# A scan kernel with other due steps, and three of sixteen contractions moved from VectorE to GpSimd

## The chip, the cores and the metric

One NeuronCore of a Trainium2 chip runs the whole program. The time is the device time of one launch in microseconds (us). TensorE (PE) does matmuls, VectorE (DVE) the scans and elementwise work on SBUF and PSUM, ScalarE (ACT) the activation functions, GpSimd (POOL) elementwise work on SBUF only, and SyncE (SP) issues the DMAs. Each engine runs its own list of instructions in order; semaphores tie them together.

## The reference

The input is x, 32 samples of 128 channels x 64 x 22. Layer 0 is a pair of Mamba blocks, one forward and one backward over the 22 positions, whose core is this recurrence, for 256 channels and 16 states:

```python
def step(h, inp):
    dt_l, B_l, C_l, u_l = inp
    dA = jnp.exp(dt_l[:, :, None] * A)
    h = dA * h + (dt_l * u_l)[:, :, None] * B_l[:, None, :]
    y = jnp.einsum('bds,bs->bd', h, C_l)
    return (h, y)
```

A projection, a layer norm and a residual follow. Layer 1 takes the sample as 1408 tokens of 128: an additive attention, in which the score of a pair of tokens is a weighted sum of sixteen tanh(f_i + g_j + b), exponentiated and masked to the tokens behind, and then a mixture of eight experts of which the best two count, each with its residual. The product with C and the sum over states in `step` is what is called the contraction below; its multiplication is the part that the change moves.

## The kernel before

The outer loop runs over samples. `body` is written out for a sample n and called inside `nc.Fori(1, NM)`; two calls stand ahead of the loop and one behind. In one pass the scans of sample n run beside the second part of the attention and the experts of sample n - 1 and the first of sample n, and beside the preparation of the units of this and the next sample.

A sample has six units: three groups of 22, 21 and 21 rows of positions (w = 484 or 462 columns) times two directions. A unit has sixteen steps, since 128 partitions hold 16 channels x 8 states, and a step covers two sets of 8 states (j = 0, 1). So a sample has 96 steps K. For each step:

- "exp": two activations on ScalarE (L824) write exp(dt A) into PSUM, one bank each, four banks in all, so steps K and K+2 share banks. They wait for "con" K-2 (`hc_done`).
- "dbu": one multiplication on GpSimd (L774) makes dt u B in SBUF tile DBU, two buffers. It waits for the scans of K-2.
- "scan": two scans on VectorE (L1151), in place in PSUM.
- "con": one multiplication on VectorE (L1161) of the scanned PSUM with CR (C, repeated over partitions) into the SBUF tile HC, a ring of four (NHC = 4). It waits for the TensorE sum of step K-4.
- "add": one job on TensorE (L968) per two steps sums HC over states into the Y bank. "gate" (L1173) multiplies it by the gate on VectorE.

Each unit is prepared beside the unit before it: "x1" (TensorE, convolution), "x2" (ScalarE tanh), "x3" (VectorE, L1182), "cp1", "cp2", then "dt1" (TensorE), "dt2" and "e" (ScalarE, L859, L860, L865), "l" (ScalarE, logarithm, L871, which needs another function table, so that a table load stands ahead of it and one behind), "sp" and "du" (GpSimd, L781, L788), and "z1" to "z3". "store" writes dt and dt u to HBM, and "load" reads them back repeated over partitions into RR, one load per two steps.

The attention's jobs are "th" (ScalarE tanh, L882, up to 512 columns), "score" (TensorE), "aexp" (ScalarE), "mask" (GpSimd), "sum" (TensorE) and "scale" (VectorE). The experts' are "ms", "x3n", "lgv", "gates", "ex", "exv" (VectorE, L1290), "out", "outc". "o", "st1", "yn", "st2", "xh", "fc", "grc" stand between the two layers.

The order on every engine is made by `plan()` and `arrange()` when the program is built. `plan` adds each job with an engine, a planned duration, a due time counted in scan steps, and the jobs that it follows; `arrange` plays the engines through and lets each take, of the jobs that are ready, the one with the smallest due time. The emitted instructions stand in that order and wait on semaphores for what they need. TensorE's and the preparation's outputs share three PSUM banks, which `arrange` hands out too.

## Time and profile before

| | us |
|---|---|
| median of 3 runs | 14594.33 (14586.7 to 14603.95) |
| the profiled execution's own time | 14594.12 |
| its span, from first to last instruction | 14592.3 |
| mean granted TensorE clock | 0.915 of full speed |
| VectorE busy | 12280.7 |
| TensorE busy (matmuls) | 12037.0 |
| ScalarE busy | 11453.1 |
| GpSimd busy | 8912.5 |

The span holds 32 samples of about 448 us each and a short head and tail. Busy times are sums over the span; idle time of an engine counts only where it is the one that others wait for. In the views of groups, the time behind the bar is how long the engine stood in front of the group's instructions, and whose instruction ended most of that.

### The profile page before, as it was taken

The page shows a single profiled execution, that of the slowest core. Times are in us where ns is not written, and L with a number is a line of the kernel's source. Part 1 is how long each engine was busy: PE and PEld are TensorE (multiplying, and loading weights), DVE is VectorE, ACT ScalarE, POOL GpSimd, SP SyncE. Part 2 cuts the span into 40 slices and gives each one's busy share as a digit, 9 for nine tenths or more (in the row PEclk, how much of TensorE's full clock was granted, in tenths as well). Part 3 has the DMA queues.
Part 4 walks back from the last instruction along what each step waited for, and adds up shares of the span by engine and source line. Part 5 has one row for each costly group of instructions (what it writes and reads, how often), then busy time and mean ns, then how long its engine had stood idle before and what let it go on. Part 6 is the DMA issues. An engine that isn't in the chain of part 4 may idle for free. (4 is left out here: it accounts for less than half of the span.)

```text
span 14592.3 us, 193647 instructions
## 1 busy us (share of the span) xinstructions
PE 12037.0 (82%) x60268; PEld 4924.2 (34%) x60268; DVE 12280.7 (84%) x16437; ACT 11453.1 (78%) x21393; POOL 8912.5 (61%) x5847
## 2 busy tenths in 40 slices
PE   5888888888888888888888888888888888888887
PEld 1333333333333333333333333333333333333333
DVE  7888888888888888888888888888888888888884
ACT  4877878777888778887787877788877878778786
POOL 5666666666666666666666666666666666666663
PEclk8998999999999999999999999999999998999998
DMA  4444444444444444444444444444444444444442
GB/s 135 140 133 133 135 133 138 135 132 136 134 139 135 131 133 135 138 137 134 134 136 133 138 134 134 136 134 139 136 133 133 137 136 138 134 133 136 132 142 62
DMA packets 1102764, 1947.30 MB, mean 133 GB/s; under 512 B 79155, under 2 KB 1080812, under 8 KB 1101678
## 3 DMA queue, kind: packets, MB, share of 16 engines
q1 hardware_dynamic: 1101678, 1933.98, 45.4%
q8 instruction: 540, 8.85, 0.3%
q14 instruction: 546, 4.47, 0.1%
HBM read 1713.50 MB, written 220.21 MB: 133 GB/s over the span
## 5 line engine op out<-in xcount | busy, mean ns | idle before, releaser
L774 POOL TENSOR_TENSOR DBU<-RR,BR 128x924 f32<-128x924 f32 (+1 forms) x3072 | 6698.7, 2184 | 3902.2 <-DVE ps L1151 3117.5
L1151 DVE TENSOR_TENSOR_SCAN ps<-ps,DBU 128x484 f32<-128x484 f32 (+1 forms) x6144 | 6749.1, 1129 | 1322.5 <-ACT ps L824 1078.0
L882 ACT ACTIVATE THS<-GR,FC 128x512 f32<-128x512 f32 (+6 forms) x10752 | 5800.5, 597 | 244.3 <-PE ps L1016 130.6
L824 ACT ACTIVATE ps<-RR,aneg 128x484 f32<-128x484 f32 (+1 forms) x6144 | 3850.4, 643 | 1600.5 <-DVE HC L1161 1059.8
L1016 PE MATMUL ps<-THS,w2b 128*32 128x512 f32 (+8 forms) x21504 | 2682.9, 532 | 1099.0 <-ACT THS L882 1024.3
L1161 DVE TENSOR_TENSOR HC<-ps,CR 128x924 f32<-128x924 f32 (+1 forms) x3072 | 3478.6, 1133 | 86.7 <-PE ps L968 8.4
L968 PE MATMUL ps<-HC,sel 128*32 128x484 f32 (+1 forms) x12288 | 2904.6, 604 | 184.3 <-DVE HC L1161 184.1
L980 PE MATMUL ps<-XP,w_conv 128*128 128x462 f32 (+1 forms) x3088 | 1454.2, 616 | 79.2 <-DVE G L1195 38.7
L1016 PEld LDWEIGHTS ps<-THS,w2b 128*32 128x32 f32 x21504 | 541.1, 111 | 2502.2 <-ACT THS L882 1810.5
L968 PEld LDWEIGHTS ps<-HC,sel 128*32 128x32 f32 x12288 | 687.3, 115 | 1969.1 <-issue 1415.1
L1092 PE MATMUL ps<-ew,X3T 128*128 128x512 f32 x1408 | 819.9, 669 | 118.7 <-DVE PR L1290 37.4
L980 PEld LDWEIGHTS ps<-XP,w_conv 128*128 128x128 f32 x3088 | 603.6, 204 | 883.6 <-issue 722.1
L781 POOL TENSOR_TENSOR DT<-DT,SP 128x462 f32<-128x462 f32 (+1 forms) x386 | 449.2, 1181 | 450.4 <-ACT SP L871 450.4
L1030 PE MATMUL ps<-XH,EX 128*128 128x129 f32 x4224 | 614.6, 301 | 99.5 <-POOL EX L799 54.6
L1106 PE MATMUL ps<-ident,PR 128*128 128x128 f32 x5632 | 686.4, 275 | 0.0
L841 ACT ACTIVATE TH<-ps 128x462 f32<-128x462 f32 (+1 forms) x772 | 423.6, 549 | 319.1 <-PE ps L981 215.8
L1106 PEld LDWEIGHTS ps<-ident,PR 128*128 128x128 f32 x5632 | 657.2, 192 | 0.0
L1030 PEld LDWEIGHTS ps<-XH,EX 128*128 128x128 f32 x4224 | 554.0, 209 | 247.6 <-issue 137.4
L1041 PE MATMUL ps<-w_fo,G 128*128 128x128 f32 x2816 | 415.8, 317 | 243.2 <-issue 204.3
L890 ACT ACTIVATE EX<-ps,b2c 128x512 f32<-128x512 f32 (+3 forms) x672 | 393.4, 585 | 273.2 <-PE ps L1016 268.8
L987 PE MATMUL ps<-XP,w_z 128*128 128x462 f32 (+1 forms) x772 | 465.5, 692 | 141.6 <-ACT DT L860 84.8
L1290 DVE TENSOR_TENSOR PR<-ps,LP 128x512 f32<-128x512 f32 x704 | 475.3, 679 | 48.4 <-PE ps L1092 39.6
(132 smaller groups left out, 10695.7 us busy)
## 6 DMA issues: line engine op xcount, KB each, us to landing
RR<-hand SPq DMA_DIRECT2D x4096, 231.0 KB
RR<-hand SPq DMA_DIRECT2D x2056, 242.0 KB
BR<-hand_bc SPq DMA_DIRECT2D x256, 231.0 KB
CR<-hand_bc SPq DMA_DIRECT2D x256, 231.0 KB
hand<-DT SPq DMA_DIRECT2D x128, 462.0 KB, 4.6
hand<-SP SPq DMA_DIRECT2D x128, 462.0 KB, 7.0
BR<-hand_bc SPq DMA_DIRECT2D x130, 242.0 KB
CR<-hand_bc SPq DMA_DIRECT2D x130, 242.0 KB
```

What stands on the lines that cost most here:

```text
L774: pool.tensor_tensor(DBU[:, K % 2, :, 0:w], RR[:, K // 2 % 2, 1, g % 2, 0:w].unsqueeze(1).broadcast_to([P, NSH, w]), BR[:, u % 2, :, 0:w], ...
L824: act.activation(ps[:, DA_BANK + K % 2 * NSH + j, 0:w], RR[:, K // 2 % 2, 0, g % 2, 0:w], ACT.Exp, scale=aneg[:, d, HALF * hb + 2 * t + pa ...
L882: act.activation(THS[:, t % RING, 0:width(p, q)], GR[:, start_of(p, q):edges(p)[1]], ACT.Tanh, bias=FC[:, 16 * kt + 4 * q + r:16 * kt + 4 ...
L968: last = pe.matmul(ps[32 * t:32 * t + 32, Y_BANK, 0:w], sel[:, par, :], HC[:, (2 * b + i) % NHC, j, 0:w], start=False, stop=(2 * r + i) % ...
L980: pe.matmul(o, w_conv[:, d, t, h * P:(h + 1) * P], taken(d, c, t), start=(t == 0), stop=False)
L1016: pe.matmul(ps[32 * q:32 * q + 32, S, at:at + L], w2b[:, r, :], THS[:, (t + q) % RING, 0:L], start=(r == 0), stop=(r == 3), skip_group_che ...
L1030: last = pe.matmul(ps[:, A, 0:P + 1], EX[:, at:at + P], XH[:, kt, :], start=(kt == 0), stop=(kt == it))
L1092: pe.matmul(ps[:, A, 0:4 * P], X3T[:, k * P:(k + 1) * P], ew[:, 4 * e:4 * e + 4, :].rearrange("p e n -> p (e n)"), start=True, stop=True). ...
L1106: pe.matmul(o, PR[:, e, :], ident[:, :], start=False, stop=False)
L1151: dve.tensor_tensor_scan(a, a, DBU[:, K % 2, j, 0:w], 0.0, ALU.mult, ALU.add).then_inc(scan_done, 1)
L1161: dve.tensor_tensor(HC[:, K % NHC, :, 0:w], ps[:, DA_BANK + K % 2 * NSH:DA_BANK + K % 2 * NSH + NSH, 0:w], CR[:, u % 2, :, 0:w], ALU.mult) ...
L1290: dve.tensor_tensor(PR[:, 4 * e:4 * e + 4, :], ps[:, bank_of[("ex", m, k, e)], 0:4 * P].rearrange("p (e n) -> p e n", e=4), LP[:, k, 4 * e ...
```

## The change

`on_pool(K)` names the steps 4, 9 and 14 of each unit. In these the two scans write to HC in SBUF instead of in place in PSUM, and the multiplication with CR is done by GpSimd, in place in HC, counted by a new semaphore `hp_done`. The scans of such a step wait for the sum of step K-4, since they write HC; the exponentials of step K+2 wait for the scans of K and no longer for the contraction. TensorE's sums, and the loads of C, wait for the count of both semaphores. The duration that `plan` is told for the moved job is 2.2, and its due time K + 1.3. Apart from that, due times are altered throughout: of x1 to x3, cp, dt, the gates, the loads (1.28 steps later), the tails of layer 1, the spans over which the tanh are spread, and the experts.

```diff
+        def on_pool(K):
+
+            g = K % NG
+            return g % 5 == 4
...
-                            add(("exp", K, j), "act", 0.58, K - 1.0 + 0.3 * j, K >= 2 and ("con", K - 2) or None,
+                            add(("exp", K, j), "act", 0.58, K - 1.0 + 0.3 * j, K >= 2 and (("scan", K - 2, 1) if on_pool(K - 2) else ("con", K - 2)) or None,
...
-                        add(("con", K), "dve", 1.07, K + 0.8, ("scan", K, 1), u and g == 0 and ("cl", u) or None, K and ("con", K - 1) or None,
+                        add(("con", K), *(("pool", 2.2, K + 1.3) if on_pool(K) else ("dve", 1.07, K + 0.8)), ("scan", K, 1),
...
-                        add(("dt2", u, h), "act", 1.1, at + 7.6 + h, ("dt1", u, h), h and ("dt2", u, 0) or None,
+                        add(("dt2", u, h), "act", 1.1, at + 8.34 + h, ("dt1", u, h), h and ("dt2", u, 0) or None,
...
-                            add(("load", j, k), "sp", 1.7, 2 * j - 3 + 0.3 * k, j > 2 and not (first and j == NG // 2 * UNITS) and ("load", j - 1, k) or None,
+                            add(("load", j, k), "sp", 1.7, 2 * j - 1.72 + 0.3 * k, j > 2 and not (first and j == NG // 2 * UNITS) and ("load", j - 1, k) or None,
...
-                spans = [(0, 6, 1, True), (7, 50, 2, True), (55, 64, 0, False), (71, 95, 1, False)]
+                spans = [(4, 8, 1, True), (11, 54, 2, True), (55, 66, 0, False), (73, 103, 1, False)]
...
-                    at = {1: 10, 2: 54, 0: 70}[b]
+                    at = {1: 16, 2: 50, 0: 78}[b]
...
+                        if what == "con":
+                            K = key[1]
...
+                            pool.wait_ge(scan_done, NSH * (K + 1))
...
+                            pool.tensor_tensor(HC[:, K % NHC, :, 0:w], HC[:, K % NHC, :, 0:w], CR[:, u % 2, :, 0:w], ALU.mult).then_inc(hp_done, 1)
...
-                                act.wait_ge(hc_done, K - 1)
+                                act.wait_ge(*((scan_done, NSH * (K - 1)) if on_pool(K - 2) else contracted(K - 2)))
...
-                            dve.tensor_tensor_scan(a, a, DBU[:, K % 2, j, 0:w], 0.0, ALU.mult, ALU.add).then_inc(scan_done, 1)
+                            if on_pool(K) and K >= NHC and j == 0:
+                                dve.wait_ge(y_sum, (K - NHC) // 2 + 1)
+                            dve.tensor_tensor_scan(HC[:, K % NHC, j, 0:w] if on_pool(K) else a, a, DBU[:, K % 2, j, 0:w], 0.0, ALU.mult,
+                                                   ALU.add).then_inc(scan_done, 1)
```

The first place is in the loop's body, steps 31 to 44, on GpSimd. The products are DBU<-RR,BR, the moved contraction is HC<-HC,CR, and YN and rs belong to the layer norm. Before:

```order
L774 TENSOR_TENSOR DBU<-RR,BR 128x968 x2
L774 TENSOR_TENSOR DBU<-RR,BR 128x2x462 x12
L733 TENSOR_TENSOR YN<-OB,lnw 128x384
L805 TENSOR_TENSOR rs<-va,mhalf 128x3
```

In the change:

```order
L801 TENSOR_TENSOR DBU<-RR,BR 128x968
L818 TENSOR_TENSOR HC<-HC,CR 128x968
L801 TENSOR_TENSOR DBU<-RR,BR 128x2x462 x6
L818 TENSOR_TENSOR HC<-HC,CR 128x2x462
L801 TENSOR_TENSOR DBU<-RR,BR 128x2x462 x5
L760 TENSOR_TENSOR YN<-OB,lnw 128x384
L818 TENSOR_TENSOR HC<-HC,CR 128x2x462
L842 TENSOR_TENSOR rs<-va,mhalf 128x3
```

The contraction of step 30 stands ahead of the product of step 32, that of step 36 between the products of steps 37 and 38, and that of step 41 ahead of the product of step 43, behind a product with the norm's weights.

On VectorE the same steps, 34 to 38, read so before (a scan is printed as SCALAR_TENSOR_TENSOR ps<-ps,DBU, a contraction as HC<-ps,CR, x3 as XC<-TH,ps):

```order
L1151 SCALAR_TENSOR_TENSOR ps<-ps,DBU 128x462 x2
L1161 TENSOR_TENSOR HC<-ps,CR 128x2x462
L1151 SCALAR_TENSOR_TENSOR ps<-ps,DBU 128x462 x2
L1182 SCALAR_TENSOR_TENSOR XC<-TH,ps 128x462
L1161 TENSOR_TENSOR HC<-ps,CR 128x2x462
L1151 SCALAR_TENSOR_TENSOR ps<-ps,DBU 128x462 x2
L1161 TENSOR_TENSOR HC<-ps,CR 128x2x462
L1151 SCALAR_TENSOR_TENSOR ps<-ps,DBU 128x462 x2
L1161 TENSOR_TENSOR HC<-ps,CR 128x2x462
L1182 SCALAR_TENSOR_TENSOR XC<-TH,ps 128x462
L1151 SCALAR_TENSOR_TENSOR ps<-ps,DBU 128x462 x2
```

In the change:

```order
L1191 SCALAR_TENSOR_TENSOR ps<-ps,DBU 128x462 x2
L1202 TENSOR_TENSOR HC<-ps,CR 128x2x462
L1191 SCALAR_TENSOR_TENSOR ps<-ps,DBU 128x462 x2
L1223 SCALAR_TENSOR_TENSOR XC<-TH,ps 128x462
L1202 TENSOR_TENSOR HC<-ps,CR 128x2x462
L1191 SCALAR_TENSOR_TENSOR HC<-ps,DBU 128x462 x2
L1191 SCALAR_TENSOR_TENSOR ps<-ps,DBU 128x462 x2
L1202 TENSOR_TENSOR HC<-ps,CR 128x2x462
L1191 SCALAR_TENSOR_TENSOR ps<-ps,DBU 128x462 x2
```

The contraction of step 36 is gone, its scans write HC, and between them and the scans of step 38 stand only the scans and the contraction of step 37.

The second place is on ScalarE near the end of the loop's body, at step 90, where the last unit's dt work stands. Exponentials of the scan are ps<-RR,aneg, tanh THS<-GR,FC, and SP<-SP behind a table load is the logarithm. Before:

```order
L882 ACTIVATE THS<-GR,FC 128x416
L865 ACTIVATE SP<-SP 128x484
L859 ACTIVATE SP<-ps 128x484
L860 ACTIVATE DT<-ps 128x484
L882 ACTIVATE THS<-GR,FC 128x512
L865 ACTIVATE SP<-SP 128x484
L871 ACT_TABLE_LOAD
L871 ACTIVATE SP<-SP 128x484 x2
L882 ACT_TABLE_LOAD
L882 ACTIVATE THS<-GR,FC 128x480
L824 ACTIVATE ps<-RR,aneg 128x462
```

In the change:

```order
L861 ACTIVATE ps<-RR,aneg 128x462 x2
L919 ACTIVATE THS<-GR,FC 128x480
L919 ACTIVATE THS<-GR,FC 128x448
L919 ACTIVATE THS<-GR,FC 128x416
L896 ACTIVATE SP<-ps 128x484
L897 ACTIVATE DT<-ps 128x484
L902 ACTIVATE SP<-SP 128x484
L908 ACT_TABLE_LOAD
L908 ACTIVATE SP<-SP 128x484 x2
L861 ACT_TABLE_LOAD
L861 ACTIVATE ps<-RR,aneg 128x462 x4
```

The first half of dt2 has gone up ahead of this piece, three tanh stand between two pairs of exponentials and the second half, and no tanh stands between the halves any more. At the very end of the body the last exponential of the scan was followed by three tanh and one attention exponential; now by an attention exponential, twelve tanh and another.

## Rows read from the trace of the kernel before

**Rows 1.** The page, part 1: busy time, share of the span, count.

```profile
span 14592.3 us, 193647 instructions
PE 12037.0 (82%) x60268; PEld 4924.2 (34%) x60268; DVE 12280.7 (84%) x16437; ACT 11453.1 (78%) x21393; POOL 8912.5 (61%) x5847
```

**Rows 2.** Windows, one sample, eight steps each: window, length, busy times, clock, DMA.

```profile
9921.06:9958.09 37.03, 35.40 (x198) 19.61 (x199) 31.69 (x51) 25.22 (x59) 25.02 (x18) 0.93 0.42 112
9958.09:9998.66 40.57, 31.73 (x128) 9.29 (x126) 35.92 (x58) 37.91 (x63) 28.97 (x22) 0.83 0.47 152
9998.66:10030.17 31.51, 30.09 (x147) 11.38 (x146) 31.34 (x35) 27.10 (x46) 18.47 (x9) 1.00 0.47 132
10030.17:10068.76 38.59, 32.03 (x166) 12.31 (x166) 29.29 (x31) 36.33 (x63) 21.16 (x14) 0.96 0.53 156
10068.76:10096.90 28.14, 23.58 (x130) 7.99 (x124) 27.42 (x27) 28.14 (x49) 18.31 (x9) 1.00 0.50 132
10096.90:10137.39 40.49, 30.99 (x152) 11.22 (x151) 31.32 (x48) 38.15 (x73) 25.40 (x19) 0.83 0.50 152
10137.39:10170.01 32.62, 29.23 (x189) 14.84 (x189) 31.13 (x51) 20.23 (x49) 24.04 (x20) 1.00 0.47 126
10170.01:10209.90 39.89, 31.85 (x180) 13.35 (x178) 36.44 (x47) 33.84 (x75) 25.81 (x19) 0.96 0.43 139
10209.90:10247.00 37.10, 36.62 (x199) 21.06 (x196) 36.27 (x68) 15.66 (x35) 23.82 (x17) 1.00 0.40 109
10247.00:10290.74 43.74, 33.37 (x130) 12.01 (x128) 34.61 (x43) 33.31 (x58) 27.43 (x20) 0.84 0.38 123
10290.74:10320.10 29.36, 27.55 (x142) 10.57 (x141) 28.59 (x31) 27.71 (x49) 17.06 (x9) 1.00 0.49 146
10320.10:10368.74 48.64, 30.48 (x145) 9.15 (x143) 29.18 (x35) 33.57 (x62) 22.78 (x16) 0.81 0.49 144
sum 447.68, PE 372.92 PEld 152.79 DVE 383.20 ACT 357.19 POOL 278.26; mean PE 31.08 PEld 12.73 DVE 31.93 ACT 29.77 POOL 23.19
```

**Rows 3.** Groups by line: operation, count, busy, mean ns, idle before, releasers.

```profile
L1151 DVE TENSOR_TENSOR_SCAN ps<-ps,DBU 128x484 f32<-128x484 f32 (+1 forms) x6144 | 6749.1, 1129 | 1322.5 <-ACT ps L824 1078.0 <-POOL DBU L774 236.0
L774 POOL TENSOR_TENSOR DBU<-RR,BR 128x924 f32<-128x924 f32 (+1 forms) x3072 | 6698.7, 2184 | 3902.2 <-DVE ps L1151 3117.5 <-DMA RR<-hand 499.8 <-issue 253.6
...
L824 ACT ACTIVATE ps<-RR,aneg 128x484 f32<-128x484 f32 (+1 forms) x6144 | 3850.4, 643 | 1600.5 <-DVE HC L1161 1059.8 <-issue 344.3 <-DMA RR<-hand 177.1
...
L1161 DVE TENSOR_TENSOR HC<-ps,CR 128x924 f32<-128x924 f32 (+1 forms) x3072 | 3478.6, 1133 | 86.7 <-PE ps L968 8.4
...
L781 POOL TENSOR_TENSOR DT<-DT,SP 128x462 f32<-128x462 f32 (+1 forms) x386 | 449.2, 1181 | 450.4 <-ACT SP L871 450.4
```

**Rows 4.** One line, L774: durations in ns (least, median, longest), starts, forms.

```profile
L774 POOL TENSOR_TENSOR DBU<-RR,BR x3072: 2127/2161/2797, 97.0 to 14384.5; 128x924 f32<-128x924 f32 x128, 128x968 f32<-128x968 f32 x64
```

**Rows 5.** Timeline of VectorE, steps 34 and 35: start, length, operation, idle before.

```profile
10075.80 2.13 DVE L1151 TENSOR_TENSOR_SCAN ps<-ps,DBU 128x462 f32<-128x462 f32 x2
...
10079.00 2.13 DVE L1151 TENSOR_TENSOR_SCAN ps<-ps,DBU 128x462 f32<-128x462 f32 x2
10081.04 0.62 DVE L1182 SCALAR_TENSOR_TENSOR XC<-TH,ps 128x462 f32<-128x462 f32 x1
```

**Rows 6.** Timeline of GpSimd in the same stretch.

```profile
10078.07 2.15 POOL L774 TENSOR_TENSOR DBU<-RR,BR 128x924 f32<-128x924 f32 x1 [1.10 <-DVE ps L1151]
```

**Rows 7.** Timeline of VectorE, where it stood for exponentials (steps 28 and 90).

```profile
10053.02 2.30 DVE L1151 TENSOR_TENSOR_SCAN ps<-ps,DBU 128x484 f32<-128x484 f32 x2 [7.95 <-ACT ps L824]
...
10335.84 1.13 DVE L1151 TENSOR_TENSOR_SCAN ps<-ps,DBU 128x462 f32<-128x462 f32 x1 [7.70 <-ACT ps L824]
```

**Rows 8.** Timeline of ScalarE ahead of the first of these.

```profile
10044.79 1.28 ACT L871 ACT_TABLE_LOAD   x1
...
10049.21 3.16 ACT L882 ACTIVATE THS<-GR,FC 128x512 f32<-128x512 f32 x5
```

**Rows 9.** Timeline of ScalarE at the turn of the loop.

```profile
10367.96 1.84 ACT L824 ACTIVATE ps<-RR,aneg 128x484 f32<-128x484 f32 x3 [12.35 <-issue]
```

More of the change, by code:

```diff
@@ L186, in unit, with pools, contracted, alike @@
             return c, d, SEQ[c] * V
+        def on_pool(K):
+            g = K % NG
+            return g % 5 == 4
+        def pools(K):
+            return sum(on_pool(k) for k in range(K + 1))
+        def contracted(K):
+            return (hp_done, pools(K)) if on_pool(K) else (hc_done, K + 1 - pools(K))
+        def alike(K):
+            k = K - 1
+            while k >= 0 and on_pool(k) != on_pool(K):
+                k -= 1
+            return ("con", k) if k >= 0 else None
         def place(g):
@@ L459, in plan @@
                         for j in range(NSH):
-                            add(("exp", K, j), "act", 0.58, K - 1.0 + 0.3 * j, K >= 2 and ("con", K - 2) or None,
-                                fresh and ("load", K // 2, 0) or None, j == 1 and ("exp", K, 0) or None)
+                            add(("exp", K, j), "act", 0.58, K - 1.0 + 0.3 * j, K >= 2 and (("scan", K - 2, 1) if on_pool(K - 2) else ("con", K - 2)) or None,
+                                fresh and ("load", K // 2, 0) or None, ("exp", K, 0) if j else K and ("exp", K - 1, 1) or None)
                         add(("dbu", K), "pool", 2.15, K - 0.5, K >= 2 and ("scan", K - 2, 1) or None, K and ("dbu", K - 1) or None,
@@ L465, in plan @@
                             add(("scan", K, j), "dve", 1.07, K + 0.3 * j, ("exp", K, j), ("dbu", K),
-                                j == 1 and ("scan", K, 0) or None)
-                        add(("con", K), "dve", 1.07, K + 0.8, ("scan", K, 1), u and g == 0 and ("cl", u) or None, K and ("con", K - 1) or None,
+                                on_pool(K) and K >= NHC and ("add", (K - NHC) // 2) or None,
+                                ("scan", K, 0) if j else K and ("scan", K - 1, 1) or None)
+                        add(("con", K), *(("pool", 2.2, K + 1.3) if on_pool(K) else ("dve", 1.07, K + 0.8)), ("scan", K, 1),
+                            u and g == 0 and ("cl", u) or None,
+                            alike(K),
                             K >= NHC and ("add", (K - NHC) // 2) or None)
@@ L472, in plan @@
                             half = r % (HALF // 2) == 0
-                            add(("add", b), "pe", 1.6 + 0.95 * half, 2 * b + 1.9, ("con", 2 * b + 1),
+                            add(("add", b), "pe", 1.6 + 0.95 * half, 2 * b + 1.8, ("con", 2 * b + 1), ("con", 2 * b),
                                 half and b and ("gate", (b - 1) // (HALF // 2)) or None, b and ("add", b - 1) or None)
@@ L532, in plan @@
                     nt = len(BLOCKS[b])
-                    at = {2: 0, 0: 40, 1: 65}[b]
-                    late = {2: 0, 0: 12, 1: 0}[b]
+                    at = {2: -1, 0: 40, 1: 63}[b]
+                    late = {2: -3, 0: 11, 1: 0}[b]
                     add(("o", i), "pe", 1.1 * nt, at + 0.5, b < 2 and ("gate", 3 + 4 * b) or None, i and ("o", i - 1) or None, frees=("oc", i))
@@ L669, in _ @@
                             if not first and u >= 2:
-                                sp.wait_ge(hc_done, NG * (u - 2) + 1)
+                                sp.wait_ge(*contracted(NG * (u - 2)))
                             sp.dma_start(hand_bc[u % 2, :, 0:w], CP[RANK:CPN, 0:w]).then_inc(st_bc, 16)
@@ L676, in _ @@
                             if not first and u >= 2:
-                                sp.wait_ge(dbu_done if what == "bl" else hc_done, NG * (u - 1))
+                                if what == "bl":
+                                    sp.wait_ge(dbu_done, NG * (u - 1))
+                                else:
+                                    sp.wait_ge(hc_done, NG * (u - 1) - pools(NG * (u - 1) - 1))
+                                    sp.wait_ge(hp_done, pools(NG * (u - 1) - 1))
                             for j in range(NSH):
@@ L963, in _ @@
                                           skip_group_check=True)
-                            pe.wait_ge(hc_done, 2 * b + 2)
+                            for K in (2 * b, 2 * b + 1):
+                                pe.wait_ge(*contracted(K))
                             for j in range(NSH):
```

24 lines of the change are left out of this document (15 added, 9 removed).

## The prediction

> **What bounds the kernel now.** I read the page's busy times first, then one sample cut into stretches, then the groups of instructions with their idle time, and last the timeline of a few places. The page [rows 1] shows no engine that is full: VectorE 84%, TensorE 82%, ScalarE 78%, GpSimd 61%. TensorE's figure is of pipelined matmuls and I give it less weight. The cut of one sample into twelve stretches of eight scan steps [rows 2] says why no engine is full: the engine that is nearly full changes from stretch to stretch. In steps 16 to 23 VectorE is busy 31.34 of 31.51 us. In steps 24 to 31 ScalarE is busy 36.33 of 38.59 and VectorE only 29.29; in steps 40 to 47 it is ScalarE 38.15 of 40.49. If I take in each stretch the busiest of VectorE, ScalarE and GpSimd, I get 31.69, 37.91, 31.34, 36.33, 28.14, 38.15, 31.13, 36.44, 36.27, 34.61, 28.59 and 33.57, together 404.2 us. The sample takes 447.7. So 43.5 us are in no engine's busy time; about 12 of them are the turn of the loop, where ScalarE stands for 12.35 us [rows 9], the rest are hand-overs and bursts.
>
> The bursts can be seen one by one. At 10053 us VectorE has stood 7.95 us for an exponential [rows 7], because ScalarE had its dt work, a table load, a logarithm and five tanh in a row ahead of it [rows 8]; at 10336 us it stood 7.70 us for the same reason in the last unit [rows 7]. Over the run VectorE waits 1078 us for exponentials in front of scans, and 236 us for GpSimd's products [rows 3].
>
> Where VectorE is the bound, its pace is plain [rows 5]: a pair of scans takes 2.13 us and the next pair starts 3.20 us after it, the contraction being between, so a step costs 3.2 us and whatever small operation stands there (0.62 for x3). GpSimd starts the product for step K+2 0.1 us after the scans of step K end, needs 2.15 us, and had stood 1.10 us for those scans [rows 5, 6].
>
> **Part one: three contractions of sixteen leave VectorE.** Per unit of 16 steps these are steps 4, 9 and 14, so 18 per sample. VectorE loses 18 x 1.13 = 20.4 us of 383.2 [rows 2, 3]. GpSimd has never run this contraction in the trace. Its nearest row is its own product on the same 924 elements, mean 2.18 us, from 2.13 to 2.80 [rows 3, 4]; there one input is broadcast, here both are full, and DT+SP, with two full inputs of 462 elements, takes 1.18 us, which scales to the same 2.2. I take 2.2; 18 of them are 39.6 us, and GpSimd goes from 278 to 318 of 448 us. The scans of these steps write to SBUF. No row shows such a scan; the contraction, which reads PSUM and writes SBUF, does 924 elements in 1.13 us and shows no penalty for it, so I take 0, with 0.1 us either way on 36 scans (3.6 us a sample) as the ends. The scan now waits for the TensorE sum of four steps before, which the contraction waited for: 2.1 us earlier. Four steps last 13 us or more, and all 3072 contractions together stood only 8.4 us for it [rows 3]; I cost it at 0. In return ScalarE may start the exponential of step K+2 when scan K ends, a contraction earlier, which helps where it stands for the contraction (1060 us in all [rows 3]).
>
> What the move puts on the path is GpSimd's queue. In every one of the 18 places the contraction of K stands ahead of the product of K+2 (the order rows of the section on the change show steps 36 and 41). Both need scan K, so the product ends 0.1 + 2.2 + 2.2 = 4.5 us after scan K. VectorE meanwhile has scans and contraction of K+1, 3.25 us, and then wants it. So VectorE would stand 1.25 us, and the 1.13 us saved is gone, unless other VectorE work lies between. I went through the 18 places in the order: in twelve there is 1 to 4 us of other work (x3 at 0.6, expert products at 0.7, statistics, gates of the experts), and nothing is lost. In six, steps 14, 36, 46, 68, 78 and 84, there is none or one small operation. That is 6 x 1.25 = 7.5 us at most, of which some falls in stretches where ScalarE is later anyway (steps 46 and 84); I take 4 us a sample, ends 0 and 7.5.
>
> **Part two: the due steps.** They change no work, only its place. I counted each engine's operations between the same scan steps in both orders and multiplied by the durations of the trace. ScalarE's changes per stretch of eight steps are -1.1, -6.1, +3.1, -5.1, -0.3, -0.8, +9.1, -4.2, +5.2, -3.9, +4.9 and -1.0 us. GpSimd's, with the contractions in, are +1.8, +2.9, +4.2, +4.4, +2.2, +3.9, -4.7, +11.3, +1.7, +3.3, +4.2 and +4.4. VectorE, with the contractions out, ends at 32.1, 28.8, 30.8, 30.9, 26.3, 28.5, 26.9, 36.1, 36.5, 28.1, 30.7 and 28.2. Added to [rows 2], the busiest of the three becomes 32.1, 31.9, 30.8, 31.2, 27.8, 37.4, 29.3, 37.1, 36.5, 30.7, 32.6 and 32.6, together 390.0: 14.2 less than the 404.2 of before. The gain is in steps 8 to 15 (6.0), 24 to 31 (5.1) and 72 to 79 (3.9), which were ScalarE's or stood behind its bursts; steps 80 to 87 lose 4.0, because tanh work moves in. Steps 40 to 47 hardly change, and steps 56 to 71 stay with VectorE and GpSimd.
>
> I keep the 43.5 us outside the busiest engine as they are. Two things could move them. The burst at the logarithm of the last unit shrinks: ScalarE had eleven operations and two table loads between two exponentials, and now has three tanh fewer there, with exponentials put between the rest [rows 7, 8], as the order rows show. But the sample's end has twelve tanh and two exponentials after the last step's exponential, where it had three and one, about 4.5 us more in front of the last sum and the turn [rows 9]. I let the two cancel.
>
> On SyncE's queue the loads still come as one pair per two steps; their due time, 1.28 steps later, only lets a store, a load of B or C or an output go ahead of one here and there. GpSimd already stands 499.8 us for them in all [rows 3], 16 us a sample. I cost this at 0, with 2 us a sample either way.
>
> **The sum.** Per sample -14.2 + 4 = -10.2 us; 32 samples: -326 us. Against the profiled execution's 14594.1 us (span 14592.3, and 0.2 us from the median of the runs) that is 14268, say 14270 us.
>
> **A rule that speaks against the move.** GpSimd ran its product in 2.13 us at best and 2.18 on average while VectorE was busy 84% of the time, so the two hardly disturb each other now [rows 1, 3, 4]. The Trainium skill, Perfetto Trace Analysis, section Optimizing Scalar/DVE Operations, warns that GpSimd and VectorE share an SBUF read port, so that moving work between them may not help. The Trainium skill, SBUF — State Buffer, section Who interferes with whom, narrows that to VectorE instructions with two SBUF inputs or in a two-port mode; the scans and contractions here read one input from PSUM, and by it nothing is lost. The first page alone would make it a rival.
>
> **The rivals.** *GpSimd's queue takes the place (slower).* If the cover in the twelve places is not there at run time, because the small operations stand elsewhere than between scan K and scan K+2 or are waited for themselves, each of the 18 places costs 1.25 + about 0.1 against 1.13 saved, and if the contraction takes the product's longest 2.80 us [rows 4] it costs 0.6 more: 18 x 0.25 to 18 x 0.85, 4.5 to 15 us a sample. With the due steps bringing nothing this gives 14740 us, up to 15080. It decides from the point where the other work between is under 0.1 us in most places. For it: GpSimd now has 37 us of work in steps 56 to 63, the most of any. Against it: it stands 1.10 us between products even at VectorE's fastest pace [rows 6].
> *ScalarE holds the pace (same).* If the exponentials stay late, what VectorE saves becomes waiting and the tanh only change place: 14594 within 30 us. For it: 1078 us of waiting for exponentials against 236 for products [rows 3]. Against it: in seven of the twelve stretches of before VectorE is on top [rows 2].
> *All of it counts (much faster).* If VectorE's 20.4 us come off whole and the bursts shrink as the stretches suggest: 20.4 x 32 = 653, so 13940 us.
> *The port.* If each scan beside a GpSimd contraction were held for it, up to 2.2 us in each of 18 places against 20.4 saved and 14.2 less busiest time: 39.6 - 10.2 = 29 us a sample at worst, half of it 14.7, so 15060 us. The row of GpSimd's product speaks against it [rows 4].
>
> **How the numbers follow.** Forecast 14270, own range 14080 to 14450 (due steps worth 60% to 130% of the count, short places 0 to 7.5 us, scans 3.6 us either way): 0.65. All counts: 0.13. Same: 0.07. Queue: 0.12. Port: 0.03. The range runs from 13950, just above the one rival, to 14620, just past no change, and leaves out the slower ones and half the tail of the much faster. Faster by over 0.2% (29 us, about what runs of this kernel can tell) 0.78, within it 0.07, slower 0.15.
>
> **What would show it.** Right: VectorE's busy time falls by about 650 us; the contraction on GpSimd shows 576 times at 2.2 us; GpSimd's busy time rises by 1250 us; the sample takes 437 us; VectorE's waiting for GpSimd's products grows from 236 us to some 400 and its waiting for exponentials falls below 1078. Wrong: the products are waited for over 800 us (the queue), the waiting for exponentials rises by what VectorE saved (ScalarE), scans or contractions are longer than 1.13 and 2.2 us (the port, or SBUF as a target), or steps 56 to 71 take over 80 us, where they took 77.

## The result, and the profile after

| | before | changed |
|---|---|---|
| median, us | 14596.11 (14586.7 to 14603.95, 4 runs) | 14723.67 (14713.91 to 14731.13, 4 runs) |
| ratio | | 1.0087 (95% interval 1.007 to 1.0105) |

The changed kernel is 0.9% slower; 2.2% faster was forecast. The page's busy times answer to [rows 1].

```profile
span 14729.4 us, 195183 instructions
PE 12133.2 (82%) x60268; PEld 5099.3 (35%) x60268; DVE 11858.1 (81%) x15861; ACT 11464.3 (78%) x21393; POOL 10118.2 (69%) x6423
```

VectorE lost 423 us of work and GpSimd gained 1206, so the move was made. The groups of instructions answer to [rows 3]; the first and the last are the scans in place and the scans into HC.

```profile
L1191 DVE TENSOR_TENSOR_SCAN ps<-ps,DBU 128x462 f32<-128x462 f32 (+1 forms) x4992 | 5456.2, 1127 | 1302.4 <-POOL DBU L801 731.8
...
L1202 DVE TENSOR_TENSOR HC<-ps,CR 128x924 f32<-128x924 f32 (+1 forms) x2496 | 2827.0, 1133 | 66.5
...
L818 POOL TENSOR_TENSOR HC<-HC,CR 128x924 f32<-128x924 f32 (+1 forms) x576 | 1255.7, 2180 | 564.8 <-DVE HC L1191 543.5
...
L1191 DVE TENSOR_TENSOR_SCAN HC<-ps,DBU 128x462 f32<-128x462 f32 (+1 forms) x1152 | 1263.1, 1120 | 134.4 <-PE ps L1006 120.0
```

The contraction on GpSimd takes 2180 ns, and a scan that writes SBUF takes 1120 ns, no more than one in place. The moved operations were priced right, so the loss is in waiting above all. GpSimd stands 565 us with such a contraction at the head of its list. VectorE's waits (total, times, longest):

```profile
DVE ps L1191 <- POOL DBU L801: 731.8, 427, 32.8
DVE ps L1191 <- ACT ps L861: 565.4, 293, 8.0
DVE T L1265 <- PE ps L1088: 384.3, 94, 9.2
DVE rc L1247 <- PE ps L1068: 365.9, 166, 43.5
...
DVE HC L1191 <- PE ps L1006: 120.0, 78, 3.1
```

Waiting for products rose from 236 to 732 us and waiting for exponentials fell from 1078 to 565 [rows 3]. The other three lines shown, 870 us, are all for TensorE. The same cut of a sample as in [rows 2]:

```profile
10011.49:10050.12 38.63, 35.59 (x177) 17.44 (x175) 31.95 (x50) 23.56 (x57) 26.07 (x18) 0.90 0.41 109
10050.12:10085.71 35.59, 29.03 (x124) 10.36 (x126) 30.94 (x46) 33.43 (x57) 30.63 (x22) 0.95 0.52 163
10085.71:10118.61 32.90, 21.31 (x104) 5.45 (x100) 31.90 (x37) 26.82 (x46) 24.34 (x13) 0.84 0.44 129
10118.61:10161.51 42.90, 38.84 (x209) 16.95 (x210) 32.80 (x37) 37.54 (x66) 24.87 (x16) 1.00 0.45 129
...
10259.01:10301.06 42.05, 36.35 (x180) 17.00 (x179) 35.60 (x57) 32.57 (x66) 34.94 (x29) 0.88 0.44 135
10301.06:10350.02 48.96, 44.31 (x253) 24.70 (x253) 36.80 (x66) 22.24 (x53) 27.36 (x19) 0.90 0.32 88
10350.02:10388.08 38.06, 31.88 (x122) 10.28 (x121) 28.32 (x36) 32.84 (x56) 27.75 (x20) 0.91 0.48 139
...
10422.43:10468.63 46.20, 31.53 (x171) 14.18 (x171) 28.36 (x35) 31.79 (x58) 28.65 (x18) 0.83 0.47 145
sum 457.14, PE 377.95 PEld 159.24 DVE 370.28 ACT 357.94 POOL 315.67; mean PE 31.50 PEld 13.27 DVE 30.86 ACT 29.83 POOL 26.31
```

Steps 8 to 15 and 72 to 79 gained 5 to 6 us, as the due steps should give. Steps 64 to 71 went from 37.10 to 48.96 us and steps 24 to 31 from 38.59 to 42.90. In both TensorE is the busiest engine now, 44.31 and 38.84 us; in steps 64 to 71 it was so before as well, by 0.35 us over VectorE [rows 2]. One sample is noisy at its turn, so the table below takes the mean of 28 samples, worked out from the start times of the scans, for the kernels that the argument needs (us for each eight steps, and the sample).

| | 0 | 8 | 16 | 24 | 32 | 40 | 48 | 56 | 64 | 72 | 80 | 88 | sum |
|---|---|---|---|---|---|---|---|---|---|---|---|---|---|
| before | 36.8 | 40.4 | 31.5 | 39.2 | 27.9 | 40.3 | 32.9 | 40.6 | 37.3 | 44.7 | 29.4 | 47.7 | 448.8 |
| changed | 39.7 | 33.8 | 33.5 | 43.1 | 27.1 | 38.5 | 32.5 | 42.0 | 48.0 | 36.5 | 33.5 | 45.2 | 453.3 |
| e1_due_only | 40.0 | 37.0 | 32.9 | 37.0 | 27.0 | 39.4 | 32.4 | 41.0 | 38.6 | 36.4 | 33.6 | 45.8 | 441.0 |
| v1_due_cut | 39.9 | 36.2 | 32.1 | 36.8 | 26.3 | 39.4 | 32.5 | 40.7 | 38.7 | 36.3 | 32.8 | 45.9 | 437.7 |
| k4_place_68 | 39.8 | 36.9 | 32.9 | 36.9 | 27.0 | 39.4 | 32.2 | 41.1 | 47.9 | 35.8 | 33.8 | 46.2 | 449.9 |
| m1_one_number_short | 39.6 | 32.5 | 32.2 | 42.4 | 26.7 | 39.1 | 32.4 | 40.7 | 41.3 | 37.7 | 32.8 | 45.5 | 443.0 |

### The profile page after: what moved, and what is told of

Same layout as the page of the kernel before. It is cut to its first block and busy times, and to the rows that moved or that the text cites. A ratio compares the mean times of both kernels' runs of the same rounds, so it can differ in the third digit from the quotient of the medians.

```text
span 14729.4 us, 195183 instructions
## 1 busy us (share of the span) xinstructions
PE 12133.2 (82%) x60268; PEld 5099.3 (35%) x60268; DVE 11858.1 (81%) x15861; ACT 11464.3 (78%) x21393; POOL 10118.2 (69%) x6423
## 5 line engine op out<-in xcount | busy, mean ns | idle before, releaser
L1191 DVE TENSOR_TENSOR_SCAN ps<-ps,DBU 128x462 f32<-128x462 f32 (+1 forms) x4992 | 5456.2, 1127 | 1302.4 <-POOL DBU L801 731.8
L919 ACT ACTIVATE THS<-GR,FC 128x512 f32<-128x512 f32 (+6 forms) x10752 | 5704.1, 597 | 448.4 <-PE ps L1054 405.5
L1006 PE MATMUL ps<-HC,sel 128*32 128x484 f32 (+1 forms) x12288 | 3160.0, 643 | 513.6 <-DVE HC L1202 399.4
L1054 PE MATMUL ps<-THS,w2b 128*32 128x512 f32 (+8 forms) x21504 | 2829.1, 526 | 677.1 <-ACT THS L919 581.3
L1202 DVE TENSOR_TENSOR HC<-ps,CR 128x924 f32<-128x924 f32 (+1 forms) x2496 | 2827.0, 1133 | 66.5
L1006 PEld LDWEIGHTS ps<-HC,sel 128*32 128x32 f32 x12288 | 803.8, 121 | 2436.2 <-issue 1810.9
L818 POOL TENSOR_TENSOR HC<-HC,CR 128x924 f32<-128x924 f32 (+1 forms) x576 | 1255.7, 2180 | 564.8 <-DVE HC L1191 543.5
L1191 DVE TENSOR_TENSOR_SCAN HC<-ps,DBU 128x462 f32<-128x462 f32 (+1 forms) x1152 | 1263.1, 1120 | 134.4 <-PE ps L1006 120.0
L1054 PEld LDWEIGHTS ps<-THS,w2b 128*32 128x32 f32 x21504 | 660.9, 113 | 2047.8 <-ACT THS L919 1176.1
L999 PE MATMUL ps<-XC,diag 128*128 128x462 f32 (+1 forms) x768 | 476.0, 707 | 160.9 <-DVE G L1214 160.9
```

Of the source, the lines that this page charges most:

```text
L818: pool.tensor_tensor(HC[:, K % NHC, :, 0:w], HC[:, K % NHC, :, 0:w], CR[:, u % 2, :, 0:w], ALU.mult).then_inc(hp_done, 1)
L919: act.activation(THS[:, t % RING, 0:width(p, q)], GR[:, start_of(p, q):edges(p)[1]], ACT.Tanh, bias=FC[:, 16 * kt + 4 * q + r:16 * kt + 4 ...
L1006: last = pe.matmul(ps[32 * t:32 * t + 32, Y_BANK, 0:w], sel[:, par, :], HC[:, (2 * b + i) % NHC, j, 0:w], start=False, stop=(2 * r + i) % ...
L1054: pe.matmul(ps[32 * q:32 * q + 32, S, at:at + L], w2b[:, r, :], THS[:, (t + q) % RING, 0:L], start=(r == 0), stop=(r == 3), skip_group_che ...
L1191: dve.tensor_tensor_scan(HC[:, K % NHC, j, 0:w] if on_pool(K) else a, a, DBU[:, K % 2, j, 0:w], 0.0, ALU.mult, ALU.add).then_inc(scan_done, 1)
L1202: dve.tensor_tensor(HC[:, K % NHC, :, 0:w], ps[:, DA_BANK + K % 2 * NSH:DA_BANK + K % 2 * NSH + NSH, 0:w], CR[:, u % 2, :, 0:w], ALU.mult) ...
```

## The two parts apart

**e1_due_only** takes every due step of the change and leaves the contractions on VectorE. **e2_move_only** is the changed kernel with the due steps of before. In both the planner makes the order of all engines anew.

```diff
 # e1_due_only
-add(("con", K), *(("pool", 2.2, K + 1.3) if on_pool(K) else ("dve", 1.07, K + 0.8)), ("scan", K, 1),
+add(("con", K), "dve", 1.07, K + 0.8, ("scan", K, 1), ...
 # e2_move_only
-at = {2: -1, 0: 40, 1: 63}[b]
+at = {2: 0, 0: 40, 1: 65}[b]
 ...
```

> The kernel before with all the new due steps, and every contraction still on VectorE. Theory one (the new due steps put jobs where VectorE stands for them: the norm's yn, the sum's scale, and the 19 us between the scans of steps 67 and 68): this kernel has that loss and VectorE's 20 us of contractions per sample as well, so 14850 to 15000 us. Theory two (the queue of GpSimd, contraction ahead of product, costs what the move saves): the due steps are worth the 14.2 us of busiest time that were counted, so about 14200 to 14400 us.

> The changed kernel with all due steps of before, so the move of three contractions alone (its own due time K + 1.3 kept). Theory one: the move is good by itself, 12 of 18 places covered, so about 14300 to 14450 us. Theory two: the products are waited for in front of scans by 700 us or more as in the change, and the time is 14600 to 14800 us.

Measured: e1 0.9839 (0.9823 to 0.9856), e2 0.9942 (0.9925 to 0.9959). Each part alone is a gain, the two together a loss: on top of the due steps the move costs 2.5 points. VectorE's waits in e1:

```profile
DVE ps L1151 <- POOL DBU L774: 427.4, 165, 32.3
DVE ps L1151 <- ACT ps L824: 406.2, 282, 7.7
```

So the shorter wait for exponentials is the due steps' doing (1078 to 406 us), and of the longer wait for products 191 us are theirs and 304 came with the move.

## What VectorE's time is worth

Both kernels keep their order and do the 18 contractions on VectorE over 8 columns only, in the order of before (v0) and of e1 (v1). They leave out the products with C for the other columns.

```diff
+v = 8 if g % 5 == 4 else w
-dve.tensor_tensor(HC[:, K % NHC, :, 0:w], ps[..., 0:w], CR[:, u % 2, :, 0:w], ...
+dve.tensor_tensor(HC[:, K % NHC, :, 0:v], ps[..., 0:v], CR[:, u % 2, :, 0:v], ...
```

> The kernel before, in its own order; the contractions of steps 4, 9 and 14 of each unit stay on VectorE but do 8 columns of each set (this leaves part of the result out). It takes some 1.0 us from VectorE at each of the places from which the change takes 1.13, and adds nothing to GpSimd, so it measures what VectorE's time is worth by itself. In full: 18 x 1.0 x 32 = 576 us, ratio 0.960. By the count of the prediction, with each stretch held by its busiest engine, VectorE's saving counts only in the seven stretches in which it is on top: some 0.975. If VectorE's time is worth nothing where the exponentials or products come next anyway: 0.995 to 1.0.

> The kernel with the due steps alone (0.984), its order kept; the same 18 contractions cut to 8 columns on VectorE (part of the result is left out). VectorE's saving in full: 0.944. In half: 0.964. Nothing: 0.980 to 0.984. The hypothesis that the changed kernel's loss is its two causes and nothing comes from VectorE wants over 0.975; the prediction's count of stretches wants 0.960.

Measured: v0 0.9936 (0.9919 to 0.9952), v1 0.9797 (0.978 to 0.9813), against 1 and 0.9839 with the contractions whole. VectorE's busy time per sample falls from 383.3 to 367.7 us in v0, and the sample by 4.0 us; in v1 by 16.5 and 3.4. By the traces a quarter of the freed time, or a fifth, reaches the end; by the ratios (0.64 and 0.42 points, 2.9 and 1.9 us a sample) it is a fifth and an eighth. Where the rest goes is in VectorE's waits of v0:

```profile
DVE ps L1151 <- ACT ps L824: 1196.5, 493, 9.4
DVE ps L1151 <- POOL DBU L774: 241.4, 140, 33.0
DVE rc L1207 <- PE ps L1030: 216.7, 85, 48.6
DVE T L1225 <- PE ps L1050: 162.4, 94, 8.1
```

Exponentials are waited for 118 us longer than in [rows 3], and most of what is left goes into waits for TensorE and for other outputs of ScalarE. The move has some 0.4 to 0.6% to win, not the 4.5% of 18 x 1.13 us. e2, which makes the move on the due steps of before, has just that, 0.6%.

## What the place on GpSimd costs

These keep e1's order on all engines and move contractions by hand on GpSimd's list, so that nothing else is planned anew. h1 puts all 18 behind the product of step K+1, h2 behind that of K+2.

```diff
+order["dve"].remove(("con", K))
+at = order["pool"].index(("dbu", min(K + 1, STEPS - 1))) + 1    # h2: K + 2
+order["pool"].insert(at, ("con", K))
```

> The order that the new due steps give without the move (that of e1_due_only, 14358 us) on every engine, and the 18 contractions put over to GpSimd by hand, each behind the product of K+1, so ahead of that of K+2; nothing else is moved. Theory three (the move is harmless or good, and the change lost because planning with it gave another order everywhere): at or below 14358 us, down to 14100. Theory two (GpSimd's queue): above 14358 by 100 us or more, towards the 14724 of the change.

> As the run before, with each contraction one place further back on GpSimd, behind the product of K+2. Theory two: clearly faster than contraction first, by 100 us or more. Theory three: within 80 us of it, and under 14358.

Measured: h1 1.0386 (1.0369 to 1.0404), h2 1.0115 (1.0097 to 1.0132). In a fixed order the move costs h1 5.5 points. h2 has the same contractions and the same wait of their scans for the sum of step K-4, and with one product more ahead of each contraction it wins back 2.7 of them, so about half of h1's loss is the place in GpSimd's list. No run takes the wait for the sum away by itself. Three sets of six moved as in h1, named by their steps in the sample, tell which places:

```diff
-            return K % STEPS in (...)
+            return K % STEPS in (25, 30, 46, 62, 73, 89)    # k1, other VectorE work between
+            return K % STEPS in (9, 20, 36, 78, 84, 94)     # k2, none between
+            return K % STEPS in (4, 14, 41, 52, 57, 68)     # k3, other GpSimd jobs behind it
```

> The order of e1_due_only (0.984 of the kernel before) with six contractions of a sample put over by hand, contraction first, at steps 25, 30, 46, 62, 73 and 89. There GpSimd's order has nothing between the products of K+1 and K+2, and VectorE has other work of 0.7 us and more between scan K and scan K+2. If the step of the prediction on covered places is right: 6 x 1.1 x 32 = 210 us less than e1, about 0.970 of before. If a place costs more than the product's lateness: 0.984 or above.

> The same at steps 9, 20, 36, 78, 84 and 94, where GpSimd has nothing between and VectorE little or nothing (0 to 0.7 us). By the prediction's price (1.25 us lost against 1.13 saved) within 0.3% of e1: 0.982 to 0.988 of before.

> The same at steps 4, 14, 41, 52, 57 and 68, where other GpSimd jobs (rs, xh, mask, x3n, ow) stand behind the contraction and ahead of the product of K+2. If these are what h1_move_by_hand_cf lost (jobs held behind a contraction that waits for its scans, and TensorE and then VectorE behind them): most of its 26 us a sample, 1.02 to 1.035 of before. If the loss is spread evenly over all 18 places: about 1.002.

Measured: k1 0.9885 (0.9868 to 0.9901), k2 0.9877 (0.9861 to 0.9894), k3 1.0321 (1.0303 to 1.0338). Places with VectorE work between and places without cost the same, some 0.4 points for six. The six with a mask, rs, xh, x3n or an output row behind the contraction cost 4.8. (Step 94 in k2 has two masks behind it too, so it is not every such job that costs.) Of these, one and two alone, the set in `on_pool` being (68,) and (4, 57):

> The due steps' order with one contraction a sample moved to GpSimd by hand, that of step 68, behind the product of step 69; rs-0, mask-1, x3n-1 and the like stand behind it. The six places of this kind cost 4.8% together, 22 us a sample, and the stretch of steps 64 to 71 showed 8.8 of them. If the cost is that place's own: 0.984 to about 1.00 (7 to 9 us a sample). If the six add up only together, since each shifts the next: under 0.99.

> As the last, with the contractions of steps 4 and 57 alone. Their stretches showed 4.4 us each: 0.984 to about 1.003. If most of the cost comes with step 68, under 0.99.

Measured: k4 1.0022 (1.0011 to 1.0034), k5 1.0016 (1.0007 to 1.0026). In k4 one contraction a sample, 2.2 us long, costs 1.8 points, as much as the two of k5; its stretch goes from 38.6 to 47.9 us. Windows of that stretch in e1 (first three) and in k4, cut at the same places of the program: the start of scan 64, the end of the sum of steps 64 and 65, the start of the next sum, and the start of scan 72.

```profile
10062.29:10081.61 19.32, 19.22 (x133) 11.67 (x132) 19.03 (x32) 13.13 (x34) 10.60 (x7) 1.00 0.40 108
10081.61:10088.44 6.83, 6.83 (x61) 5.44 (x63) 5.39 (x8) 2.88 (x9) 5.00 (x3) 1.00 0.57 168
10088.44:10101.88 13.44, 13.44 (x59) 5.21 (x52) 11.36 (x26) 5.13 (x10) 8.93 (x8) 0.87 0.28 72
```

```profile
10227.59:10246.91 19.32, 19.23 (x132) 11.60 (x131) 15.78 (x20) 13.13 (x34) 8.61 (x4) 1.00 0.40 107
10246.91:10262.03 15.12, 11.13 (x60) 8.51 (x63) 7.68 (x18) 2.87 (x9) 8.97 (x6) 0.61 0.29 80
10262.03:10276.36 14.33, 14.33 (x59) 6.09 (x51) 11.42 (x27) 5.29 (x10) 8.92 (x8) 0.82 0.22 64
```

The first part takes 19.32 us in both. The second takes 15.12 in place of 6.83 for the same work on TensorE, 60 matmuls to 61: they are busy 11.13 in place of 6.83 us, and stand 4 us. The timelines of k4, VectorE, GpSimd and TensorE, show the chain.

```profile
10247.06 1.12 DVE L1193 TENSOR_TENSOR_SCAN HC<-ps,DBU 128x462 f32<-128x462 f32 x1 [3.44 <-PE ps L1008]
...
10256.39 0.16 DVE L1249 TENSOR_SCALAR rc<-ps 128x1 f32<-128x1 f32 x1 [3.32 <-PE ps L1070]
...
10262.05 1.12 DVE L1267 SCALAR_TENSOR_TENSOR T<-YN,rs,ps 128x128 f32<-128x128 f32 x4 [3.89 <-PE ps L1090]
```

```profile
10251.12 2.14 POOL L820 TENSOR_TENSOR HC<-HC,CR 128x924 f32<-128x924 f32 x1 [6.42 <-DVE HC L1193]
10253.22 1.26 POOL L762 TENSOR_TENSOR YN<-OB,lnw 128x512 f32<-128x512 f32 x1
10254.44 0.45 POOL L838 TENSOR_TENSOR EX<-EX,above 128x128 f32<-128x128 f32 x1
```

```profile
10248.86 0.46 PE L1144 MATMUL ps<-ident,T 128*128 128x128 f32 x2 [1.95 <-DVE PR L1333]
...
10255.15 1.20 PE L1070 MATMUL ps<-XH,EX 128*128 128x129 f32 x4 [2.04 <-POOL EX L838]
...
10258.88 0.80 PE L1089 MATMUL ps<-ident,XB 128*128 128x128 f32 x2
```

Scan 68 now waits for the sum of steps 64 and 65, which in e1 only the contraction needed: VectorE stands 3.44 us. GpSimd stands 6.42 us with the contraction at its head, and behind it are the layer norm's product and a mask that were ready; in e1 they ran in that time. VectorE waits for what comes of these, 3.32 and 3.89 us (0 and 1.45 in e1). The Trainium skill, TensorE: Matmul & The Clock Gate, section What's actually happening, has the array run at 1.2 or 2.4 GHz according to how busy it has been; the trace agrees, with 0.61 behind the two waits and 1.00 where there was none.

## Which of it is in the changed kernel

In the changed kernel's GpSimd list a product follows directly on 15 of the 18 contractions, in h1 on 11. Five kernels change one thing each in the changed kernel, or undo one. e3, s1 and s2 are planned anew, so the order changes in other places as well; e4 leaves out the products with C for all but 8 columns.

```diff
 # e3_product_first (the product of K+2 goes ahead of the contraction)
-*(("pool", 2.2, K + 1.3) if on_pool(K) ...
+*(("pool", 2.2, K + 1.7) if on_pool(K) ...
 # s2_duration
+*(("pool", 2.3, K + 1.3) if on_pool(K) ...
 # e4_short_contraction
-pool.tensor_tensor(HC[:, K % NHC, :, 0:w], HC[:, K % NHC, :, 0:w], CR[:, u % 2, :, 0:w], ...
+pool.tensor_tensor(HC[:, K % NHC, :, 0:8], HC[:, K % NHC, :, 0:8], CR[:, u % 2, :, 0:8], ...
 # s1_one_number (due step of the tail of group 1: o, st1, yn, st2, xh, fc)
-at = {2: -1, 0: 40, 1: 63}[b]
+at = {2: -1, 0: 40, 1: 65}[b]
 # x1_log_ahead
+order["act"].remove(("exp", 29, 0))
+order["act"].insert(order["act"].index(("l", 2)) + 1, ("exp", 29, 0))
```

> The changed kernel with the moved contraction due at K + 1.7 and not K + 1.3, so that GpSimd makes the product of step K+2 ahead of the contraction of step K. Theory two: VectorE's waiting for products falls from 732 us to under 350, and the time from 14724 to about 14400 us. Theory one: waiting moves to TensorE's sums and the places of the norm stay, 14650 to 14750 us. As the order comes out anew everywhere, 1% either way would tell neither.

> The changed kernel, same order on every engine, but GpSimd's contraction covers 8 columns of each set and not 462 or 484, some 0.2 us in place of 2.2; the products with C are left out for the other columns. Theory two: the time falls by what the queue costs, 18 x 1.2 us a sample, to about 14050 us, and the waiting for products to under 300 us. Theory one: it falls by less than 200 us, since VectorE stands for the norm and for TensorE at the same places.

> The changed kernel with one due number of before put back, the start of the last block's norm (65 in place of 63). In the order it puts the norm's yn and statistics behind the scans of step 69, and a score and a sum ahead of xt on TensorE; the order up to step 65 is untouched. If the 19 us between the scans of steps 67 and 68 are the order's doing alone: steps 64 to 71 come down from 48 to about 39 us, and the time by 250 to 300 us, to about 14440. If the waiting only moves on, less than 100 us.

> The changed kernel with the planned duration of the moved contraction 2.3 in place of 2.2, which changes no instruction, only the order that planning gives. Theory three: a change without any meaning moves the time by up to 1% either way, 14580 to 14870 us. Against it: the time stays within 40 us of 14724.

> The order of the changed kernel on every engine, with one exponential of step 29 in the loop's body moved behind unit 2's logarithm on ScalarE. In the change that exponential waits for the contraction of step 27 and the logarithm, the start of the next unit's data, waits behind it, 5 us later than in e1. If the chain from logarithm over store and load to the first product of unit 2 sets steps 24 to 31: they fall from 43 to 39 or 40 us and the time by about 100 us, to 1.001 of before. If not: no change, or slower, since step 29 starts later.

| | ratio | 95% interval |
|---|---|---|
| e3_product_first | 0.995 | 0.9932 to 0.9968 |
| e4_short_contraction | 0.993 | 0.9914 to 0.9947 |
| s1_one_number | 0.998 | 0.997 to 0.9989 |
| s2_duration | 1.0098 | 1.0081 to 1.0115 |
| x1_log_ahead | 1.0112 | 1.0095 to 1.0129 |

The time of the contraction on GpSimd (223 ns in e4) accounts for 1.6 points, one due step for 1.1 (s1). Both gave back less than was expected, and in e4 products are still waited for 515 us. The other order that s2's planned duration makes costs no more than the noise. e3 is 1.4 points below the change, but not in the way that was expected: products are waited for 545 us and not under 350, and most of its gain is in steps 24 to 31 (43.1 to 35.7 us), in an order that differs all over, so it does not tell what the product's place alone is worth. x1 does not settle why steps 24 to 31 are long: it brings unit 2's logarithm forward by only 1.6 us, and the stretch falls from 43.1 to 42.3. What the one number does is seen in VectorE's timeline of the changed kernel, and in TensorE's:

```profile
10321.28 0.35 DVE L1249 SCALAR_TENSOR_TENSOR T<-ps,rc,T 128x128 f32<-128x128 f32 x1
10327.39 1.12 DVE L1265 SCALAR_TENSOR_TENSOR T<-YN,rs,ps 128x128 f32<-128x128 f32 x4 [5.76 <-PE ps L1088]
...
10332.96 2.13 DVE L1191 TENSOR_TENSOR_SCAN HC<-ps,DBU 128x462 f32<-128x462 f32 x2 [3.06 <-PE ps L1006]
```

```profile
10323.38 0.49 PE L1087 MATMUL ps<-ident,XB 128*128 128x128 f32 x2
...
10325.46 0.48 PE L1088 MATMUL ps<-lnb,ones 1*128 1x128 f32 x2
10325.87 0.59 PE L1087 MATMUL ps<-ident,XB 128*128 128x128 f32 x2
10326.40 0.79 PE L1088 MATMUL ps<-lnb,ones 1*128 1x128 f32 x2
10327.12 0.64 PE L1054 MATMUL ps<-THS,w2b 128*32 128x128 f32 x8
10327.68 1.91 PE L999 MATMUL ps<-XC,diag 128*128 128x462 f32 x2
10329.52 2.52 PE L1006 MATMUL ps<-HC,sel 128*32 128x462 f32 x6
```

"xt" of group 1 (L1087 and L1088, small matmuls whose result "yn" takes) stands ahead of the sum of steps 64 and 65 (L1006) on TensorE, and "yn" (L1265) ahead of scan 68 on VectorE. The scan waits for the sum, so VectorE stands 5.76 us for the one and 3.06 for the other; 18.85 us pass between the scans of 67 and 68. Within it TensorE's clock falls: a pair of matmuls of "xt" (L1088) goes from 0.48 to 0.79 us. With 65 the scan goes first, 12.46 us pass, and that stretch has a granted clock of 1.00 where the changed kernel has 0.82. e1 has the number 63 as well; its scan 68 needs no sum and is planned ahead of "yn".

## Do the two causes add up, and is there a version that wins?

m1 is s1 and e4 in one, m2 is s1 and e3 in one.

> The changed kernel with the tail's due 65 in place of 63 and GpSimd's contraction 8 columns long (part of the result is left out). Alone they gave back 1.07% and 1.57%. If they are separate causes they add: 1.0087 - 0.0264 = 0.982, where the due steps alone (0.984) less VectorE's worth of 0.4% give 0.980; so between 0.979 and 0.985 says that these two are the whole loss. Above 0.990: they overlap, as both would be seen in the same stretch (steps 64 to 71), and something else is left to find.

> The changed kernel with the tail's due 65 and the contraction planned due 0.4 steps later, so that the product goes ahead of it on GpSimd. The later due alone gave 0.995, 65 alone 0.998, against 1.0087 as changed. If they add: 0.984, level with the due steps alone and no better, since VectorE's freed time is worth 0.4%. If both act through the same stretch (steps 64 to 71): 0.992 to 0.995. Under 0.981 would be a kernel that beats both, and would speak against the reading that the move has nothing to give.

Measured: m1 0.9892 (0.9875 to 0.991), between the two answers that were expected, and m2 0.9967 (0.9954 to 0.998). They don't add: 2.0 points together against 2.6 apart. Both act in steps 64 to 71: there s1 takes off 6.6 us a sample, e4 2.8, and m1 6.7. m1 stays 1.0 point above v1_due_cut (0.9797), which has nearly the same work on VectorE and none of it on GpSimd. By the table that is steps 24 to 31 (+5.6 us) and 64 to 71 (+2.6), less 3.7 in steps 8 to 15. In steps 24 to 31 of m1 TensorE is busy 39.6 of 42.4 us in the mean of 28 samples (at full clock in the one sample read), where v1 has 34.9 of 36.8: the replanned order puts more of TensorE's work there. The traces show one more thing in that stretch, the start of the table load ahead of unit 2's logarithm. These two lines are of the changed kernel and of e1, where scan 24 starts at 10118.61 and 9885.01 us:

```profile
10137.66 1.28 ACT L908 ACT_TABLE_LOAD   x1
```

```profile
9893.45 1.28 ACT L871 ACT_TABLE_LOAD   x1
```

The load comes 19.0 us behind scan 24 in the changed kernel and 8.4 in e1. Over 28 samples it comes 17.0 to 19.0 us behind in the changed kernel, s1, s2, e4, x1 and m1, and the stretch takes 42.3 to 43.2 us; it comes 8.4 to 10.0 behind in e1, v1, e3, m2, the h and the k kernels, and the stretch takes 35.4 to 38.2. So the long stretch belongs to the order that planning gave, and not to the move as such, since the h and k kernels have the move without it. Whether the late logarithm or TensorE's work makes it long is a reading; no run puts either back alone, and it stays open. Keeping the move and mending both places gives m2, better than before by 0.3% and behind the due steps alone. The fastest kernel that does all the work is e1_due_only, 0.9839.

## Why the prediction was wrong

**The prices of the operations held.** 2.18 us for the contraction (2.2), 1120 ns for the scans into SBUF, GpSimd +1206 (+1250).

**The count of the busiest engines held too.** I forecast 390.0 us for the sum over stretches; the 28 samples give 390.9. The due steps alone take it from 404.7 to 398.2, and the sample fell by 7.8 us, somewhat more.

**The step that failed is "I keep the 43.5 us outside the busiest engine as they are."** They became 453.3 - 390.9 = 62.4. A list of stretches with the busiest engine in each has room in it only if the saved time isn't waited away, and v0 shows that it is: the same count gives that kernel -8.6 us a sample and it got -4.0. So the 20.4 us of VectorE, which I let count wherever it was on top, were worth 2 to 4. The rest of the growth is in what the next three steps left out, and in the part of steps 24 to 31 that stays open.

**"In twelve ... nothing is lost" failed.** k1 should have gained 6 x 1.13 us over e1 by it and lost 1.5 (2.1 by the ratios). k2, with six places like my short ones, lost 1.8 us, somewhat more than the 7.5 - 6.8 = 0.7 of my upper end. By v0 and v1 VectorE's time in six places is worth about 1 us and not 6.8, so there was little for the cover to save. The larger miss is what I looked at: only the product of K+2 behind the contraction. k4's timeline shows the cost come from the other jobs queued on GpSimd, for which TensorE and then VectorE wait; k3 and k5 are at places of the same kind.

**The wait for the sum of four steps before, "I cost it at 0", failed.** Judged by the contraction's 8.4 us [rows 3] it was slack. But the scan stands a contraction earlier, and what was on VectorE between scan 67 and scan 68 could no longer be passed. The moved scans stand 120 us for sums, and in k4 it is the first link of a chain of 9 us a sample. What it costs by itself no run shows.

**"I give it less weight", of TensorE, failed.** [rows 2] had it at 36.62 of 37.10 us in steps 64 to 71, above VectorE; there a late input is paid in full, and again in the clock. It was on top in steps 0 to 7 too, 35.40 us against VectorE's 31.69. My list of the busiest engines left it out. With it the changed kernel's sum is 404.3 us against 408.8 before: 4.5 us less, not 14.

**The rivals.** The queue rival's 14740 is near the 14724 by luck: its price was the product's wait alone, and it had the due steps bring nothing, where they brought 1.6%. Its sign, over 800 us, did not come (732). The sign that did was steps 56 to 71, 90.0 us where over 80 was named. ScalarE's rival is out for the change as a whole, with exponentials waited for 565 us, but what it said of the move, that VectorE's saving becomes waiting, is most of what v0 showed. The port did not touch the scans; what it did is below. VectorE's busy time fell by 423 us and not by 650: scans and contractions lost 681, and other operations took more.

## What to carry to other kernels

Before work is moved off the busiest engine, make it shorter where it is: that one run tells about what the move can bring, here some 0.5% for 4% of VectorE's time. Then ask of the new place not how long the operation takes, but how long it will stand at the head of an in-order list, and who needs what is queued behind it. A due time that did little harm can become costly once an instruction behind it gets a new wait, so a planned order has to be looked over again at each new wait. The Trainium skill, Perfetto Trace Analysis, section Identifying the Most-Contended Engine, says to work first on the engine with the highest occupancy; here that was VectorE at 84%, and v0 and v1 show it worth an eighth to a quarter of what was taken off, since the engine that comes last changes from stretch to stretch.
